# The first combining and the two Mamba layers in one program per engine, with the first unit's head between the groups

**Profile.** One profiled execution on the slowest core, in us unless ns is written; L12 is line 12 of the kernel. 1 busy time (PEld: TensorE's weight loads), 2 busy tenths in 40 slices (PEclk: granted clock), 3 DMA queues, 4 the chain that ended last, 5 costly groups with the idle time before them and its releaser, 6 DMA issues. The chain is left out here.

```text
span 2957.1 us, 40914 instructions
## 1 busy us (share of the span) xinstructions
PE 2125.4 (72%) x11440; PEld 1504.6 (51%) x11440; DVE 2141.9 (72%) x3774; ACT 1621.5 (55%) x2551; POOL 2291.3 (77%) x1431
## 2 busy tenths in 40 slices
PE   2218999238888888888888888888887522199991
PEld 2216777115555555555555555555555422177770
DVE  6622222429999999999999999999999688312223
ACT  2313333457677776777767777676777244133332
POOL 3764666429999999999999999999999537646662
PEclk9999999669999999999999999999999655599995
DMA  8524444435555556555555555656555322034445
GB/s 312 185 85 116 111 110 110 163 123 170 179 174 176 178 176 182 169 178 181 169 185 177 179 176 170 182 175 179 175 173 176 125 95 89 26 101 111 108 98 178
DMA packets 330634, 452.82 MB, mean 153 GB/s; under 512 B 47584, under 2 KB 171153, under 8 KB 328288
## 3 DMA queue, kind: packets, MB, share of 16 engines
q1 hardware_dynamic: 297120, 420.75, 47.8%
q0 software_dynamic: 30720, 24.63, 3.1%
q10 hardware_dynamic: 2688, 6.29, 0.6%
HBM read 375.18 MB, written 88.83 MB: 157 GB/s over the span
## 5 line engine op out<-in xcount | busy, mean ns | idle before, releaser
L1519 POOL TENSOR_TENSOR Hst<-Hst,Cb 128x1024 f32<-128x1024 f32 x512 | 1196.7, 2366 | 15.1 <-DVE Hst L1447 10.2
L1447 DVE TENSOR_TENSOR_SCAN Hst<-dA,DBX 128x512 f32<-128x512 f32 x768 | 891.4, 1202 | 5.8 <-ACT dA L1378 5.8
L1651 PE MATMUL Y_a<-ident,Hst 128*128 128x128 f32 x4096 | 540.3, 286 | 100.1 <-POOL Hst L1519 100.1
L780 POOL DMA_INDIRECT y_rows<-ye,rows_out x320 | 392.6, 1227 | 260.6 <-DVE ye L754 180.3
L1651 PEld LDWEIGHTS Y_a<-ident,Hst 128*128 128x128 f32 x4096 | 482.4, 147 | 200.2 <-POOL Hst L1519 119.3
L1441 DVE TENSOR_TENSOR DBX<-DTX,Bb 128x512 f32<-128x512 f32 x768 | 488.3, 682 | 31.3 <-ACT DTX L1327 31.3
L1378 ACT ACTIVATE dA<-dt,lt 128x511 f32<-128x511 f32 x768 | 489.0, 710 | 12.0 <-ACT dblT L1292 12.0
L725 ACT ACTIVATE hT<-H,b 128x615 f32<-128x615 f32 x256 | 197.8, 773 | 386.5 <-PE H L705 382.2
L568 POOL DMA_INDIRECT xe_slots<-xn,sidx x256 | 255.0, 996 | 176.5 <-issue 118.9
L1334 ACT ACTIVATE DBX<-dt,lt 128x512 f32<-128x512 f32 x256 | 177.2, 692 | 277.6 <-DVE Hst L1447 277.6
L690 PE MATMUL Y<-w,hT 128*128 128x128 f32 (+1 forms) x2560 | 318.1, 276 | 2.1 <-DVE ye L754 2.1
(11 more groups left out here) (151 smaller groups left out, 2778.4 us busy)
## 6 DMA issues: line engine op xcount, KB each, us to landing
Cb<-bc_rows SPq DMA_DIRECT2D x512, 256.0 KB, 3.8
Bb<-bc_rows SPq DMA_DIRECT2D x384, 256.0 KB, 3.6
w<-in_w SPq DMA_DIRECT2D x128, 256.0 KB, 4.0
Bs<-bc_rows SPq DMA_DIRECT2D x128, 256.0 KB, 5.2
xe_slots<-empty SPq DMA_DIRECT2D x10, 1983.4 KB, 19.2
xe<-xe_slots SPq DMA_DIRECT2D x64, 258.0 KB
yk<-y_rows SPq DMA_DIRECT2D x32, 512.0 KB, 5.5
y_rows<-zeros SPq DMA_DIRECT2D x8, 1024.0 KB, 8.6
```

What stands on the lines that cost most here:

```text
L780: nc.gpsimd.indirect_dma_start(out=y_rows, in_=ye[0:n, q, s, :], in_offset=None, out_offset=bass.IndirectOffsetOnAxis(ap=rows_out[0:n, q, ...
L1447: v_.tensor_tensor_scan(H[:, n % RH, h, :], dA[:, m % RA, h, :], DBX[:, h, :], 0.0, ALU.mult, ALU.add).then_inc(scanned, 1)
L1519: g_.tensor_tensor(H[:, n % RH], H[:, n % RH], Cb[:, s, :].unsqueeze(1).to_broadcast([P, EH, L]), ALU.mult).then_inc(h_times_c, 1)
L1651: ins = mm(Y[:, t, h * P:(h + 1) * P], H[:, n % RH, h, t * P:(t + 1) * P], ident[:], is_transpose=True, start=False, stop=(n == NST - 1 an ...
```

**Old kernel.**

- time, median of 3: 2956.3 us (2955.3 to 2959.41)
- the profiled execution's own time: 2958.88 us
- its span: 2957.1 us
- busy: TensorE / VectorE / ScalarE / GpSimd: 2125.4 / 2141.9 / 1621.5 / 2291.3 us

**Task.**

```python
x = L0_attn_x
x = x + 0.5 * ffn(layernorm(x))        # MoE: 32 experts, top 2, capacity 615
x = x + mamba_stack(layernorm(x))      # 2 layers, then a last layernorm
x = x + 0.5 * ffn(layernorm(x))

# the end of ffn, "the combining": each token sums its two experts' rows
y = (y_flat.reshape(T, K, D) * w[..., None]).sum(axis=1)

# one Mamba layer on h = layernorm(x); D_INNER 256, D_STATE 16, L 512
xc, z = split(h @ in_w.T)
xc = silu(conv4(xc) + cb)
dt, Bm, Cm = split(xc @ xp_w.T)
dt = softplus(dt @ dtp_w.T + dtp_b)
dA = exp(dt[..., None] * A)
dBu = (dt * xc)[..., None] * Bm[:, :, None, :]
h_t = dA_t * h_(t-1) + dBu_t           # the scan over L
y = sum_n(h_t * C_t) + xc * Dp
x = (y * silu(z)) @ out_w.T + x
```

**Change tried.** The combining becomes a class `Combine` with one function per engine and group. For the first MoE its calls are put into the layers' program: one block per engine holds the groups and then the units, without a barrier between them. SyncE loads unit 0's residual ahead of group 4 (`HEAD_AT`) and unit 1's ahead of group 7; VectorE takes their statistics ahead of groups 3 and 6; ScalarE's pieces of unit 0's head stand between its scalings and normalisations. One buffer, `both`, holds X and the combining's tiles (`tail`), and later dA (over X) and H (over `tail`); VectorE waits at state 4 of unit 0 for the combining's stores. All engines' unit code is straight-line. The second MoE's combining is the same class in a block of its own, its group loop unrolled.

```diff
+class Combine:
+
+
+
+    def __init__(self, nc, f, T, D, X, tail, gate_wt, y_rows, out_dst, ln_dst, neg_half, sb, named_sem):
+        GT = self.GT = 8
+        self.nc, self.ln_dst, self.X, self.gate_wt, self.neg_half = nc, ln_dst, X, gate_wt, neg_half
+        self.NG = T // P // GT
+        n = 2 * GT * D
+        self.yk = tail[:, 0:2 * n].rearrange("p (q k t d) -> p q k t d", q=2, k=2, t=GT)
+        self.xo = tail[:, 2 * n:3 * n].rearrange("p (q t d) -> p q t d", q=2, t=GT)
+        self.xln = tail[:, 3 * n:4 * n].rearrange("p (q t d) -> p q t d", q=2, t=GT)
...
+    def load_results(self, sp, g):
+        par = g % 2
+        if g >= 2:
+            sp.wait_ge(self.summed, 2 * g - 2)
+        for k in range(2):
+            sp.dma_start(self.yk[:, par, k], self.y_v[g, k]).then_inc(self.y_loaded[par], 16)
+
+    def store_sum(self, sp, g):
+        par = g % 2
+        sp.wait_ge(self.summed, 2 * g + 2)
+        sp.dma_start(self.out_v[g], self.xo[:, par]).then_inc(self.out_stored[par], 16)
...
+    def sum_group(self, dve, g):
+        v, par, GT = self.nc.vector, g % 2, self.GT
+        dve.wait_ge(self.y_loaded[par], 32 * (g // 2) + 32)
+        if g >= 2:
+            dve.wait_ge(self.out_stored[par], 16 * (g // 2))
+            if self.ln_dst is not None:
+                dve.wait_ge(self.ln_ready, g - 1)
+        for t in range(GT):
+            k = g * GT + t
+            ins = v.scalar_tensor_tensor(
+                self.xo[:, par, t:t + 1, :], self.yk[:, par, 0, t:t + 1, :],
+                self.gate_wt[:, k:k + 1, 0], self.X[:, k:k + 1, :], ALU.mult, ALU.add)
+        ins.then_inc(self.summed, 1)
+        dve.wait_ge(self.summed, 2 * g + 1)
+        dve.wait_ge(self.scaled, g + 1)
+        v.tensor_tensor(self.xo[:, par], self.xo[:, par], self.yk[:, par, 1], ALU.add).then_inc(self.summed, 1)
+        dve.wait_ge(self.summed, 2 * g + 2)
+        if self.ln_dst is not None:
+            if g >= 2:
+                dve.wait_ge(self.group_scalars, 4 * g - 4)
+            for t in range(GT):
+                ins = v.bn_stats(self.gstat[:, par, t, :], self.xo[:, par, t, :])
+            ins.then_inc(self.group_stats, 1)
+            own_wait(dve, self.spare_d, self.group_stats, g + 1)
+            for t in range(GT):
+                ins = v.bn_aggr(self.gmv[:, par, t, :], self.gstat[:, par, t, :])
+            ins.then_inc(self.group_mv, 1)
...
+    def norm_scalars(self, pool, g):
+        p_, par = self.nc.gpsimd, g % 2
+        own_wait(pool, self.spare_p, self.group_mv, g + 1)
+        if g >= 2:
+            own_wait(pool, self.spare_p, self.ln_ready, g - 1)
+        ch = Chain(pool, self.group_scalars, 4 * g)
+        ch.step(p_.tensor_scalar(self.gve[:, par], self.gmv[:, par, :, 1], EPS, None, ALU.add))
...
+    def scale_second(self, act, g):
+
+        par = g % 2
+        act.wait_ge(self.y_loaded[par], 32 * (g // 2) + 32)
+        for t in range(self.GT):
+            k = g * self.GT + t
+            ins = self.nc.scalar.activation(self.yk[:, par, 1, t, :], self.yk[:, par, 1, t, :], ACT.Identity,
+                                            scale=self.gate_wt[:, k, 1:2])
+        ins.then_inc(self.scaled, 1)
+
+    def layer_norm(self, act, g):
+        par = g % 2
+        act.wait_ge(self.group_scalars, 4 * g + 4)
+        if g >= 2:
+            act.wait_ge(self.ln_stored[par], 16 * (g // 2))
+        for t in range(self.GT):
+            ins = self.nc.scalar.activation(self.xln[:, par, t, :], self.xo[:, par, t, :], ACT.Identity,
+                                            bias=self.gnmr[:, par, t:t + 1], scale=self.grstd[:, par, t:t + 1])
+        ins.then_inc(self.ln_ready, 1)
+        act.wait_ge(self.ln_ready, g + 1)
+        act.dma_start(self.ln_v[g], self.xln[:, par]).then_inc(self.ln_stored[par], 16)
...
+    HEAD_AT = (4, 7)
...
-        dA = sb("dA", [P, RA, EH, L])
-        H = sb("Hst", [P, RH, EH, L])
+
+        n = RA * EH * L
+        dA = both[:, 0:n].rearrange("p (r h l) -> p r h l", r=RA, h=EH)
+        H = both[:, n:2 * n].rearrange("p (r h l) -> p r h l", r=RH, h=EH)
+        c = make_combine(sb)
...
-        def units(fori, body):
-
-
-            for layer in range(NL):
-                first, last = NSEQ * layer, NSEQ * (layer + 1)
-                for u in (first, first + 1):
-                    body(u, u % 2, layer)
-                with fori(first // 2 + 1, last // 2 - 1) as j:
-                    for par in range(2):
-                        body(2 * j + par, par, layer)
-                for u in (last - 2, last - 1):
-                    body(u, u % 2, layer)
+        def units(body):
+
+
+            for u in range(NU):
+                body(u, u % 2, u // NSEQ)
...
-                load_head_residual(0)
-                load_head_residual(1)
+                for g in range(c.NG):
+                    if g == HEAD_AT[0]:
+                        sp.wait_ge(c.ln_stored[0], 16)
+                        load_head_residual(0)
+                    if g == HEAD_AT[1]:
+                        load_head_residual(1)
+                    if g >= 2:
+                        c.store_sum(sp, g - 2)
+                    c.load_results(sp, g)
+                for g in (c.NG - 2, c.NG - 1):
+                    c.store_sum(sp, g)
                 load_for_pool(0, 0)
                 for n in range(B_AHEAD):
                     if n in NORM:
                         load_b(0, 0, NORM.index(n))
-                units(sp.Fori, body)
+                c.sums_stored(sp)
+                c.norms_stored(sp)
+                units(body)
...
-                act.wait_ge(zero_pads, 3)
+                c.scale_second(act, 0)
+                c.scale_second(act, 1)
+                c.layer_norm(act, 0)
+                c.scale_second(act, 2)
+                c.layer_norm(act, 1)
+                c.scale_second(act, 3)
+                c.layer_norm(act, 2)
+                normalise(0)
+                c.scale_second(act, 4)
+                scale_hT(0, 0)
+                c.layer_norm(act, 3)
+                c.scale_second(act, 5)
+                c.layer_norm(act, 4)
+                silu_x(0, 0, 0)
+                c.scale_second(act, 6)
+                silu_z(0, 0)
                 act.preload_act_table_set(EXP_LN)
+                c.layer_norm(act, 5)
+                store_bc(0, 0)
+                act.wait_ge(zero_pads, 2)
                 nc.scalar.activation(ln_one[:], one[:], ACT.Ln).then_inc(ln_one_ready, 1)
                 act.wait_ge(ln_one_ready, 1)
                 nc.scalar.activation(neg_ln_one[:], ln_one[:], ACT.Identity, scale=-1.0).then_inc(ln_one_ready, 1)
                 act.wait_ge(ln_one_ready, 2)
-                start(pieces)
-                units(act.Fori, body)
+                c.scale_second(act, 7)
+                softplus_parts(0, 0)
+                c.layer_norm(act, 6)
+                softplus_exp(0)
+                softplus_log(0)
+                c.layer_norm(act, 7)
+                copy_dt(0, 0)
+                normalise(1)
+                copy_dtx(0)
+                act.wait_ge(zero_pads, 3)
+                units(body)
...
+                        if u == 0 and n == RH // 2:
+                            c.sums_stored(dve)
+                            c.norms_stored(dve)
...
+                v_.memset(one[:], 1.0).then_inc(zero_pads, 1)
+                for g in range(c.NG):
+                    for v in range(2):
+                        if g == HEAD_AT[v] - 1:
+                            statistics(v)
+                            aggregate(v)
+                    c.sum_group(dve, g)
+                own_wait(dve, spare_d, c.summed, 2 * c.NG)
                 v_.memset(dA[:, :, :, 0:1], 0.0).then_inc(zero_pads, 1)
-                v_.memset(one[:], 1.0).then_inc(zero_pads, 1)
-                statistics(0)
-                aggregate(0)
-                statistics(1)
-                aggregate(1)
-                start(pieces)
-                for u in range(NU):
-                    body(u, u % 2, u // NSEQ)
+                units(body)
...
-                norm_scalars(0)
-                norm_scalars(1)
+                for g in range(c.NG):
+                    for v in range(2):
+                        if g == HEAD_AT[v] - 1:
+                            norm_scalars(v)
+                    c.norm_scalars(pool, g)
                 start(pieces)
-                units(pool.Fori, body)
+                units(body)
...
-                units(pe.Fori, body)
+                units(body)
...
+        both = sb("both", [P, 2 * NT * D])
+        gate_wt = sb("gate_wt", [P, NT, 2])
+        X = both[:, 0:NT * D].rearrange("p (t d) -> p t d", t=NT)
+        tail = both[:, NT * D:2 * NT * D]
+        neg_half = consts[6]
+        emit_moe(nc, 0, T, E, CAP, F, io["x"], None, X, gate_wt, w, (xe_dram, y_rows), consts, sem, packs)
+
+        def first_combine(sb_a):
```

(105 more changed lines are left out.)

**Estimate beforehand.** VectorE was taken to bound the layers (398.46 of 400 us busy), so only the first product's earlier start counted: 2956.3 - 28 = 2928 us, range 2919 to 2939.

**After the run.** Run time went down by 1.0%.

The changed kernel takes 2928.57 us (median of 4 runs, 2928.06 to 2930.57) against 2957.51 us before in the same comparison (2955.3 to 2959.41). The ratio is 0.990 with a 95% interval of 0.9888 to 0.9912: 28.9 us, or 1.0%, faster. That lies in the predicted range of 2919 to 2939 us and 0.6 us from the predicted 2928.

What follows compares the result with a forecast made beforehand.

Steps and rivals of the forecast that it cites:

- the start of the first scan: Gap before unit 0's first product: it comes at about 634 to 637 instead of 663.7 us, everything behind shifting 28 us.
- some 14 us of the head's work: ScalarE between the combining groups: head work, less one table load of 1.28 us, coming ahead of the step making u1.
- 4 of them as hidden in ScalarE's waits: ScalarE in the first combining: perhaps 4 of the head's 14 us go into its short waits.
- u1 ready 10 us later, at 620 us: ScalarE in unit 0's head: u1 ready about 10 us after 609.6, when group 6's normalisation ended before the change.
- the 9 us of before for TensorE's sums: Unit 0's head, from u1 (650.07) to the copy of dt (659.00): 9 us, kept unchanged.
- from dt to the first product 4.7: End of unit 0's head, from the copy of dt to VectorE's first product (663.71): 4.7 us, kept unchanged.
- a margin of 2 us: First product of unit 0: given as about 634 to 637 us, with 28 us earlier put into the sum.
- the last group's normalisation fits into the 9 us of TensorE's sums: ScalarE at the combining's end: the last normalisation fits into the 9 us from u1 to dt.
- The missing barrier and stage change: Between combining and layers: the change of stage was named only as part of the 55 us gap, without its own size.
- Straight-line code: Layers' units: unrolling the other engines gives back almost nothing, at most 6 us over four stretches; none counted.
- the fetch of the code of 32 units: Layers: four engines fetching unrolled code hold VectorE up 1.2 us per unit, about 2966 us; slower overall given 0.04.
- The second combining: Combining of the second MoE, now unrolled: left as it is, no gain or loss counted.

**Why the prediction was right.**

**The main cause: the serial head of unit 0, most of all its pieces on ScalarE, was moved between the groups of the first combining.** From the combining's first sum to VectorE's first product of the layers the kernel before took 107.3 us and the changed one 79.3 us, 28.0 us less, of a measured 28.9 (2957.51 to 2928.57 us). With ScalarE's pieces of the head put back behind the groups, and unit 1's load and statistics with them, the stretch took 100.2 us and the kernel 2951.18 us; with unit 0's load and statistics put behind the groups too, 107.5 us and 2955.59 us, not told apart from the kernel before (2957.02 us in that comparison). So by the stretches the order on ScalarE is worth 20.9 us and the early load and statistics 7.3 us, of which 1.0 is a difference in TensorE's clock between the two executions; by the ratios to before it is 24 and 4 us. That the order on ScalarE carries most of the gain is shown, the split only to some 3 us.

**The claim that the start of the first scan is what counts, and that everything behind it shifts by as much.** Right. From the first product to the last gating product the layers take 1676.5 us in the profile against 1677.1 before, and all behind them 615.7 against 616.3. VectorE is busy 398.46 of 400 us in steady layers in both, so an earlier start is kept to the end.

**The forecast of the stretch, term by term.** Before, ScalarE's last but one normalisation (group 6) ended at 609.6 us. The forecast let some 14 us of the head's work onto ScalarE, between the groups, ahead of u1 (the part of softplus that TensorE's last sums wait for); it counted 4 of them as hidden in ScalarE's waits, and so had u1 ready 10 us later, at 620 us. It was ready at 622.35, of which 0.8 us are a later start of the combining in this profile. The busy time from the first sum, before up to the end of that normalisation and changed up to u1, shows where the rest is:

```profile
core 0: us, PE busy (x) PEld busy (x) DVE busy (x) ACT busy (x) POOL busy (x), PEclk, DMA share, GB/s
556.37:609.61 53.24, 0.00 (x0) 0.00 (x0) 45.52 (x200) 41.08 (x119) 19.72 (x29) 0.50 0.77 268
```

```profile
557.21:622.35 65.14, 18.03 (x36) 7.42 (x36) 47.79 (x217) 54.85 (x141) 25.60 (x40) 0.63 0.72 241
```

ScalarE is busy 13.8 us more (54.85 against 41.08), as forecast, but its idle time shrinks only from 12.2 to 10.3 us: 1.9 us were hidden, not 4. That is the term that was mis-sized. The likely reason, argued and not tested, is that the engines wait for each other over the double-buffered groups; VectorE had waits of 1.79 and 2.14 us for ScalarE at the last group. From u1 to dt the forecast kept the 9 us of before for TensorE's sums, measured 9.5; from dt to the first product 4.7, measured 4.7.

**What was luck.** These terms add up to a first product at 633.7 us, 30 us earlier than before. The forecast said 634 to 637 and put 28 us into its sum, a margin of 2 us for which it gave no term. The first product came at 636.55, 27.2 us earlier: the margin covered the 2.1 us too much that were counted as hidden. That the time was met to 0.6 us is more than the terms deserve; the mechanism and its size within 3 us are what was right.

**The claim that the last group's normalisation fits into the 9 us of TensorE's sums.** Right, with room: ScalarE waits 5.33 us for the sums behind it. When the exponential and the logarithm were put ahead of the normalisation of group 6, two normalisations fitted, and the first product came 2.7 us earlier in the stretch.

**The missing barrier and stage change.** The prediction gave them no term of their own. With one program per engine but the whole head serial, the stretch took 107.5 us against 107.3, and the kernel 2955.59 us against 2957.02. Part of it was a gain of 1.8 us up to the normalisation of x, which the same execution lost again on TensorE at a lower clock; so the traces put what leaving out the barrier is worth by itself between nothing and some 2 us; it is not settled closer. Most of the gap that the barrier seemed to make is the landing of the last normalised group, which unit 0's load has to wait for in any serial order: 2.6 us from the last store's issue to the load without the barrier, 4.0 us with it.

**Straight-line code, no effect that can be told.** The prediction counted nothing for it and named the fetch of the code of 32 units as the strongest way to slower, at 2966 us with 1.2 us per unit. With the loops put back in ScalarE, GpSimd, TensorE and SyncE the layers were 0.9 us longer over all 32 units, as much as between two kernels that both have straight-line code (1676.5 and 1677.4 us); the ratio to before was 0.9905 (0.9887 to 0.9923) against 0.9900. The trace shows what the unrolled code costs elsewhere: the two queues for instructions carry 164 packets instead of 107, 1.91 MB instead of 1.16, in all 0.3% of the DMA engines' time. The Trainium skill, "Runtime: NRT & Kernel Launch", section "Instruction fetch mechanics", says that the sequencer streams straight code by sequential prefetch and that a taken branch out of the current window forces a fetch before execution goes on. By that, unrolling could have helped; the traces have no more than those 0.9 us of it. A likely reason, not tested, is that VectorE, which sets the pace with 398.46 busy us in 400, had no loop before, and the engines that lost theirs are less busy. A smaller effect than the spread between runs, some 0.2%, can't be excluded.

**The second combining.** It was left out of the sum. From its first sum to the end of the span it took 42.7 us before and 43.9 us with its group loop unrolled; the same code took 42.6 to 43.2 us in the traces of the four experiments. The second MoE ahead of it took 1.8 us less than before, and in those four traces between 2.1 us less and 0.8 us more. So neither is told apart from no change.

**What to carry to other kernels.**

Where one engine is full through a long phase, look at the stretch ahead of its first instruction: if that is a serial chain over several engines, and the phase before has idle slots on each, laying the chain between that phase's pieces can hide most of it. Here 48.6 us lay between the last normalisation and the first product, and the first product came 28.0 us earlier after the first sum; the 14 us from u1 on stayed serial. Estimate the new start by adding the chain's own busy time on the engine that both share (here ScalarE), less what fits into its waits (here 1.9 of 12.2 us of idle time), and then keep what of the chain comes last. Taking the barrier out by itself brought some 2 us at most in the traces here; above all it made the interleaving possible, together with buffers that both phases can hold at once.

**What was not expected of the hardware.**

TensorE's clock in the short head differed between runs of the same instructions. In the changed kernel the sums over u1 ran at a granted clock of 0.51 (the 1.2 GHz level) from 622 to 627 us and of 1.00 (2.4 GHz) from 627 to 632. There TensorE had waited 8.7 us ahead of the sums. The timeline shows the level in the time of each pair of matmuls:

```profile
622.49 2.05 PE L1636 MATMUL HB_a<-rel,ident 128*128 128x512 f32 x2 [8.66 <-ACT u L1331]
624.33 1.91 PE L1637 MATMUL HB_a<-ux,ident 128*128 128x512 f32 x2
...
628.20 1.02 PE L1637 MATMUL HB_a<-ux,ident 128*128 128x512 f32 x2
```

In three traces with a serial head (the kernel before, the one with only ScalarE's part behind the groups, the one with the whole head behind them) the first 16 convolutions took 8.60, 9.14 and 9.85 us, at a mean granted clock of 0.83, 0.78 and 0.72. Read microsecond by microsecond, the clock rose from 0.50 to 1.00 about 3.0, 4.1 and 5.5 us after the first convolution's start; TensorE had been idle 85 to 94 us, then had the transposition's 1.1 us, a gap of 0.87 us, and the same instructions back to back in all three. With the head between the groups, three traces whose code is the same up to there had 9.30, 9.18 and 9.78 us for them. So a serial chain with such an engine in it has an uncertainty of over 1 us (9.85 against 8.60 in one step of it) that no edit explains.
